# A Mamba block on 8 cores: one of four convolution taps moves from GpSimd to ScalarE

**Trace summary.** The page is one execution under the profiler, slowest core; times in us unless marked ns, Lnnn a source line. Parts: engine busy times, 40 slices in busy tenths (PEclk is TensorE's granted clock), DMA queues, the critical chain, the costliest instruction groups (busy, mean ns, idle before and its releaser), DMA issues.

```text
span 1886.6 us, 34399 instructions; the slowest of 8 cores (1878.4 to 1886.6 us)
## 1 busy us (share of the span) xinstructions
PE 1391.5 (74%) x9057; PEld 727.5 (39%) x9057; DVE 1732.0 (92%) x1615; ACT 1324.9 (70%) x2353; POOL 1011.5 (54%) x855
## 2 busy tenths in 40 slices
PE   6777687777867777787868687777876677676665
PEld 3343344333444443343434343343443333333322
DVE  6568989998999999999999999999999999999973
ACT  6488688887677778787667777788676566655532
POOL 2323488885557777875456877877352332333102
PEclk9898888988988989888989889998988678777788
DMA  9545454654433333333523333351512111011101
GB/s 166 88 79 115 73 91 90 109 102 94 90 70 57 68 72 77 73 76 79 99 34 68 71 73 79 63 109 30 101 24 57 40 29 45 16 40 29 51 1 45
DMA packets 93067, 130.76 MB, mean 69 GB/s; under 512 B 33108, under 2 KB 55892, under 8 KB 92884
## 3 DMA queue, kind: packets, MB, share of 16 engines
q0 software_dynamic: 34992, 73.84, 25.4%
q1 hardware_dynamic: 57892, 54.73, 9.7%
HBM read 179.30 MB, written 23.07 MB: 107 GB/s over the span
## 4 chain that ended last, share of the span: by engine, by line
PE 28%; DVE 27%; issue 19%; ACT 14%; POOL 9%; DMA 1%; DVEq 1%; ACTq 0%; POOLq 0%; SPq 0%
DVE hl L1235 18%; PE psX L740 6%; ACT da L1017 6%; PE psG L658 5%; PE psG L645 4%; PE psY L756 4%; DVE hm L1247 4%; PE psG L685 3%; DVE st L1185 3%; PE psG L723 3%; POOL cacc L466 2%; POOL lnb L463 2%; ACT L1017 1%; POOL mb L472 1%; POOL l L472 1%
## 5 line engine op out<-in xcount | busy, mean ns | idle before, releaser
L1017 ACT ACTIVATE da<-dtt,pa 128x512 f32<-128x512 f32 x1024 | 720.1, 720 | 394.5 <-DVE hl L1235 392.7
L1235 DVE TENSOR_TENSOR_SCAN hl<-da,hcol,psX 128x512 bf16<-128x512 f32 x768 | 924.0, 1259 | 20.7 <-PE psX L740 16.8
L740 PE MATMUL psX<-diagB,wT 128*128 128x128 bf16 x4096 | 439.9, 236 | 394.3 <-DVE hl L1235 376.1
L740 PEld LDWEIGHTS psX<-diagB,wT 128*128 128x128 bf16 x4096 | 306.5, 105 | 661.3 <-issue 582.3
L756 PE MATMUL psY<-hm,ident_sb 128*128 128x512 bf16 x1024 | 440.9, 431 | 2.5 <-DVE hl L1235 1.9
L1247 DVE TENSOR_TENSOR hm<-hl,crep 128x2048 bf16<-128x2048 bf16 x256 | 365.0, 1426 | 0.2 <-DVE hl L1235 0.2
L1235 DVE TENSOR_TENSOR_SCAN hl<-da,psX 128x512 bf16<-128x512 f32 x256 | 294.3, 1200 | 57.7 <-PE psX L740 42.8
L443 POOL TENSOR_TENSOR dtt<-dtt,sp 128x512 f32<-128x512 f32 x64 | 82.2, 1285 | 311.5 <-ACT sp L1006 311.0
L645 PE MATMUL psG<-hT,win 128*128 128x512 bf16 x896 | 245.6, 424 | 2.1 <-ACT sp L1001 1.1
L466 POOL TENSOR_TENSOR cacc<-cacc,lnb 128x512 f32<-128x512 f32 x144 | 200.4, 1392 | 22.2 <-POOL lnb L463 1.3
L463 POOL TENSOR_SCALAR lnb<-craw,wcol 128x512 f32<-128x512 f32 x144 | 138.1, 959 | 24.7 <-POOL cacc L466 16.4
(11 more groups left out here) (139 smaller groups left out, 1692.0 us busy)
## 6 DMA issues: line engine op xcount, KB each, us to landing
win<-w_in POOLq DMA_DIRECT2D x112, 256.0 KB, 4.8
wdt<-w_dt POOLq DMA_DIRECT2D x64, 256.0 KB, 4.8
wxr<-w_x POOLq DMA_DIRECT2D x28, 512.0 KB, 5.7
xr<-x SPq DMA_DIRECT2D x20, 512.0 KB, 5.6
d_sz<-zst SPq DMA_DIRECT2D x64, 128.0 KB, 2.4
szl<-d_sz SPq DMA_DIRECT2D x64, 128.0 KB, 3.3
y<-fb SPq DMA_DIRECT2D x14, 512.0 KB, 3.4
d_yg<-ygs SPq DMA_DIRECT2D x48, 128.0 KB, 1.9
```

What stands on the lines that cost most here:

```text
L740: mm = e.matmul(psX[g % NX][:, q * 128:(q + 1) * 128], wT[:, p * CH + q * 128:p * CH + (q + 1) * 128], diagB[:, s * CH + q * 128:s * CH + ...
L1017: e.activation(da[:, b:b + CH], dtt[:, p * CH:(p + 1) * CH], AF.Exp, scale=pa[:, it * 16 + s:it * 16 + s + 1]).then_inc(ac_da.sem, ac_da.u ...
L1235: e.tensor_tensor_scan(hl[:, q * CH:(q + 1) * CH], da[:, b:b + CH], psX[g % NX][:, 0:CH], init, ALU.mult, ALU.add).then_inc(v_ss.sem, v_ss ...
```

**Timings so far.**

| quantity | value |
|---|---|
| median of 3 runs | 1886.21 us |
| the profiled execution | 1888.1 us |
| its span, slowest core (range of the 8 cores) | 1886.6 us (1878.4 to 1886.6) |
| VectorE (DVE) busy | 1732.0 us, 92% |
| TensorE (PE) busy | 1391.5 us, 74% |
| ScalarE (ACT) busy | 1324.9 us, 70% |
| GpSimd (POOL) busy | 1011.5 us, 54% |
| chain that ended last | PE 28%, DVE 27%, issue 19%, ACT 14%, POOL 9% |

**Computes.**

```python
xz = inputs @ W_in                       # 1024 -> 2 x 2048
x, z = jnp.split(xz, 2, axis=-1)
x = lax.conv_general_dilated(x, conv_w, window_strides=(1,), padding=[(D_CONV - 1, 0)], ...,
                             feature_group_count=D_INNER) + conv_b      # 4 causal taps per channel
x = jax.nn.silu(x)
dt_in, Bm, Cm = jnp.split(x @ W_x, [D_MODEL, D_MODEL + D_STATE], axis=-1)
dt = jax.nn.softplus(dt_in @ W_dt + b_dt)
y = _selective_scan(x, dt, -jnp.exp(A_log), Bm, Cm, D)   # state = exp(dt*A)*state + dt*B*x, 16 states
out = (y * jax.nn.silu(z)) @ W_out
# around it: x = x + layernorm(out), and then x = x + layernorm(ffn(layernorm(x))), one expert picked
```

**Modification.** For chunks 1 to 3 ScalarE now also writes `cacc` with the tap of the newest token (weight 3), straight from the bank after the raw copy, as it did for chunk 0 already. GpSimd's plain first tap is gone; it adds the other three taps (weights 0 to 2), each a tap and a sum. The number of sums stays three. The wait for the SiLU that last read the buffer of `cacc` moves from GpSimd to ScalarE's raw copy.

```diff
--- before.py
+++ after.py
@@ -454,17 +454,14 @@
             raw, a = conv_slots(c, j)
             t = ctap[:, 0:CH]
             e.wait_ge(ac_g.sem, ac_g.of("xz", c, "x", j))
-            if c > 0:
-                e.wait_ge(ac_silu.sem, ac_silu.of(*divmod(n - 2, NT)))
-            e.tensor_scalar(a, raw[:, 0:CH], wcol[:, j * 4:j * 4 + 1], 1.0, ALU.mult, ALU.mult).then_inc(
-                po_cv.sem, po_cv.up("tap", c, j, 0))
-            for k in range(1, 4):
-                e.wait_ge(po_cv.sem, po_cv.n)
+            for k in range(3):
+                if po_cv.n:
+                    e.wait_ge(po_cv.sem, po_cv.n)
                 e.tensor_scalar(t, raw[:, k:k + CH], wcol[:, j * 4 + k:j * 4 + k + 1], 1.0, ALU.mult,
                                 ALU.mult).then_inc(po_cv.sem, po_cv.up("tap", c, j, k))
                 e.wait_ge(po_cv.sem, po_cv.n)
                 e.tensor_tensor(a, a, t, ALU.add).then_inc(
-                    po_cv.sem, po_cv.up("conv", c, j) if k == 3 else po_cv.up("sum", c, j, k))
+                    po_cv.sem, po_cv.up("conv", c, j) if k == 2 else po_cv.up("sum", c, j, k))
 
         def pool_norm(e, key, dst, src, o):
 
@@ -913,13 +910,13 @@
             n = c * NT + j
             if c > 0:
                 conv_done(e, *divmod(n - 1, NT))
+                e.wait_ge(ac_silu.sem, ac_silu.of(*divmod(n - 2, NT)))
             elif j >= 4:
                 conv_done(e, 0, j - 4)
                 e.wait_ge(ac_silu.sem, ac_silu.of(0, j - 4))
             e.copy(raw[:, 0:3], tails[:, j * 3:j * 3 + 3]).then_inc(ac_silu.sem, ac_silu.up("halo", c, j))
             e.copy(raw[:, 3:3 + CH], ps[:, 0:CH])
-            if c == 0:
-                e.activation(conv_slots(c, j)[1], ps[:, 0:CH], AF.Identity, scale=wcol[:, j * 4 + 3:j * 4 + 4])
+            e.activation(conv_slots(c, j)[1], ps[:, 0:CH], AF.Identity, scale=wcol[:, j * 4 + 3:j * 4 + 4])
             e.wait_ge(ac_silu.sem, ac_silu.of("halo", c, j))
             e.copy(tails[:, j * 3:j * 3 + 3], ps[:, CH - 3:CH]).then_inc(ac_g.sem, ac_emptied(*key))
```

**Forecast.** The prediction took the kernel to be bound by VectorE's chain of scans, with GpSimd's taps off that path. It summed 1886.2 - 2 + 4 - 3.5 = about 1884.7 us, range 1878.5 to 1891.

**Outcome.** New time over old: 0.9975, so close to no change.

The change took the kernel from 1886.53 us to 1883.04 us (medians of 11 executions each, run on the same chip). The ratio is 0.9975, with a 95% interval of 0.9966 to 0.9983: faster by a quarter of a per cent. A second measurement, beside the last experiment, gave 0.9977 (0.9966 to 0.9988).

A forecast was written before the change was run, and what follows sets the result against it.

The forecast's parts named there:

- within 0.2% of before: Whole kernel: time within 0.2% of the kernel before, chance 0.50, against 0.32 for faster and 0.18 for slower.
- GpSimd's 45 us less give back some 1.6 us at the product, perhaps 3, at 0.036 us for each us of its work: Product hm on VectorE: less contention with GpSimd gives back about 1.6 us, perhaps 3 if later stages lose more.
- the 2 us in the sum: Product hm on VectorE: the gain from GpSimd's relief, entered in the sum as -2 us.
- A tenth to a sixth of ScalarE's 33 us is exposed, 3 to 5 us: ScalarE after the raw copy: its added tap holds back bank and next exponential, mostly hidden, 3 to 5 us exposed.
- A shorter convolution lets the loads of win and wv be issued earlier, which takes back 3 to 4 us at the psX waits: Loads behind the convolution: issued up to 0.9 us earlier, taking back 3 to 4 us at the psX waits.
- If a third of ScalarE's 33 us lands on the scans, 1895 us: Scans, through da and the late bank: strongest contrary case, with GpSimd's relief worth 2 us; slower had chance 0.18.
- The two terms that didn't come about, 4 and -3.5 us: ScalarE's exposed tap, adding 4 us, and earlier loads of win and wv at the psX waits, taking back 3.5 us.
- the product's term: Product hm on VectorE: less contention with GpSimd, entered in the sum as -2 us.

The follow-up runs named there:

- the last experiment: The change, with GpSimd's first tap of a convolution waiting only for the raw copy, so its chain starts earlier: 1892.59 us, ratio 1.0027 to the kernel before.

**Why the time fell, and why the prediction named the wrong reason.**

The kernel went from 1886.5 to 1883.0 us (ratio 0.9975). The forecast was 1884.7 us, range 1878.5 to 1891. The time lies in the range and on the side of the point. But "within 0.2% of before" had been held the likeliest case, with a chance of 0.50, and the gain is 0.25%; and the steps of the sum did not hold.

**The cause.** VectorE's scans and products (`hm`, 128x2048 bf16 with two inputs) follow each other with little idle time (2% in one stretch with convolutions, 8% in the densest). A product that starts while GpSimd runs a tap, a sum or the product for dt waits until that operation is all but ended; what it takes above 1.195 us, its undisturbed time, is called its hold. The change moved GpSimd's operations against the products: a product took 1.42 us on average before and 1.40 us after in the mean of eight cores, 4.6 us less hold a core over 256 products (57.9 to 53.3 us), against 1.4 us more idle time. It is where the work lies in time, not how much there is:

- With exactly the change's operations on every engine, but GpSimd's chain of taps and sums no longer starting behind ScalarE's tap, and so earlier (by the median 0.24 us after the raw copy in place of 0.88), the kernel took 1892.6 us, against 1882.7 us for the change on the same chip. In the stretches in which chunks 1 to 3 are convolved, the convolution's sums held products for 24.9 us a core in the first and 2.5 us in the second.
- With the tap taken off GpSimd and nothing added to ScalarE, it took 1887.5 us (ratio 1.0003): 45 us of GpSimd's work gone, no gain that can be measured, holds up from 57.9 to 62.5 us.
- With a tap's work put back on GpSimd behind each convolution of the change, it took 1880.4 us (0.9970), as fast as the change.
- With GpSimd's last sum for an output tile (`fb` plus `xr`, 128x1024) cut in halves, the same work, the kernel before took 1881.6 us (0.9967), with 7.0 us less hold. The change took 1880.2 us (0.9951, with an interval that meets the change's own) and had 9.7 us less hold.

ScalarE's tap therefore does two things. It computes, and in the change it delays GpSimd's shorter chain so that the product at an item's end goes first. Neither does this alone: with ScalarE's tap added to the kernel before and GpSimd's chain left as long as it was, the convolution's sums held products for 11.4 us a core, where it was 6.4. The change gave back most of what it won. Holds met while GpSimd was issuing a load of weights went from 12.0 to 1.8 us a core, and holds by the convolution's sums from 6.4 to 2.5; but products now ran into the 2.35 us sum of `fb` and `xr`, 4.6 to 11.9 us. Which holds go and which come was read from the traces; apart from that last sum no run moved them one by one.

**Step by step.**

- *"GpSimd's 45 us less give back some 1.6 us at the product, perhaps 3, at 0.036 us for each us of its work."* Failed, and this is the main miss. The contention was rightly seen, but taken as a rate on the amount of work. The relief alone made the holds longer by 4.6 us. The relief was also smaller than 45 us: GpSimd's busy time fell by 31 us, as products stretched its sums. That the holds fell by 4.6 us in the change, in the direction of the 2 us in the sum, has the other reason given above.
- *"A tenth to a sixth of ScalarE's 33 us is exposed, 3 to 5 us."* Failed. ScalarE's tap added alone to the kernel before gave 1885.6 us, ratio 0.9997 (0.9981 to 1.0012), and its trace had 76.3 us of VectorE's idle time where the kernel before had 79.8. The room was read rightly (22.7 us of waits for scans in the dense stretch, of which 13.8 are left), and it was enough.
- *"A shorter convolution lets the loads of win and wv be issued earlier, which takes back 3 to 4 us at the psX waits."* Failed. The scans' waits ended by `psX` on the slowest core were 16.8 + 42.8 = 59.6 us before and 18.2 + 44.5 = 62.7 us after (25.4 us of each lie before the first scan). Loads were not what these waits hung on: TensorE waited 1.0 us for `win` in the whole span before, and 1.3 us after. From the end of the raw copy to the end of the convolution the change took 9.9 us on average and the kernel before 10.5, so it ended 0.5 us earlier, not 0.9, in part because the chain now starts behind ScalarE's tap. In the two runs in which it took 9.2 us (the relief alone) and 9.1 us (the chain started earlier), the waits for `psX` from 200 us on, 29.4 us a core before and 30.6 us in the change, were 26.1 and 25.2 us. But they were 21.1 us with ScalarE's tap alone, where the convolution took 10.8 us; so its end isn't all that sets them, and what does stays open. GpSimd's later operations do come near the path the other way: with two extra ones behind each convolution TensorE waited 2.26 us for `wv` in one place, VectorE then 0.77 us for `mb`, and the kernel took 1895.7 us (1.0039).
- *"If a third of ScalarE's 33 us lands on the scans, 1895 us."* Did not happen: ScalarE's tap alone cost nothing that can be measured.

The two terms that didn't come about, 4 and -3.5 us, all but cancelled in the sum. That left the product's term, which was right in sign by chance, so the nearness of 1884.7 to 1883.0 us is luck.

**Not settled.** The two halves of the change do not add up: ScalarE's tap alone gave 0.9997 and GpSimd's relief alone 1.0003, together they gave 0.9975. Re-dealt collisions would look like this, and no model here says ahead of a run which products will be held. But it holds for the slowest core alone. In the mean of the eight cores, over the timed executions, ScalarE's tap alone was 4.1 us below the kernel before, the relief alone 1.4 us and the change 4.3 us. Much of what the metric shows between these kernels is how far the slowest core lies above the mean, and no run explains that spread.

TensorE's clock also has a part. Its granted clock was 0.93 and 0.91 after in the two windows of the profile, 0.89 before in both, but VectorE's idle time, through which a faster TensorE would have to act, did not fall. At group 12 of item 12 of chunk 1 the scan waited 1.0 to 1.9 us on seven of eight cores before, and on none after. The windows around it in the kernel before and the kernel after (PEclk is the third number from the end):

```profile
876.00:884.00 8.00, 6.92 (x26) 3.01 (x27) 6.30 (x6) 5.75 (x11) 0.00 (x0) 0.59 0.32 98
```

```profile
876.00:884.00 8.00, 7.14 (x51) 3.84 (x50) 8.00 (x8) 6.67 (x14) 3.81 (x2) 1.00 0.63 150
```

TensorE had waited for the last SiLU of the chunk just before, for 2.2 us in both. Before, its clock was at the lower level (1.2 GHz) for nearly all of what followed, and eight projection matmuls took 3.57 us; after, it stayed at 2.4 GHz and they took 1.89 us. In the run with a tap's work put back, which is as fast as the change, all eight cores have that wait again, so it doesn't carry the result.

**What to carry to other kernels.**

When VectorE and GpSimd are both busy, look at each slow operation of VectorE in the timeline and name the GpSimd operation that was under way. What counts is what is under way when the critical engine issues, and how long it still runs, so short operations on GpSimd can be better than a long one of the same total, as with the sum in halves. Work added to an engine with room can pay by delaying another one; work taken away can cost. Before crediting a gain of a quarter of a per cent to less work, run each half of the change by itself, and run once with the same work and another start.

**What the runs showed of the hardware.**

The product `hm` has two inputs in SBUF. Its hold is as long as the rest of GpSimd's operation. In the traces of four kernels (before, after, GpSimd's relief alone, and the chain started earlier; eight cores each) the sum `fb` plus `xr` held 240 products: with 1.58 us of it left on average the product was lengthened by 1.47 us, each time by the rest less 0.11 us. The same holds for `wv` (0.59 us left, 0.48 us longer, 377 times) and for dt's sum (181 times, 0.48 and 0.38). It holds for a tap, with a single tensor input, as well: with 0.2 us or more of one left, 425 products were lengthened by that rest less 0.11 to 0.13 us (0.47 and 0.35 us on average). One in the trace of the change:

```profile
779.52 0.69 POOL L460 TENSOR_SCALAR lnb<-craw,wcol 128x512 f32<-128x512 f32 x1 [0.17 <-POOL cacc L463]
779.73 1.56 DVE L1244 TENSOR_TENSOR hm<-hl,crep 128x2048 bf16<-128x2048 bf16 x1
```

The other way round, a product that began no later than 0.1 us after a tap had begun was not held, and the tap was.

This agrees with the Trainium skill, "SBUF — State Buffer", section "Who interferes with whom", which says that VectorE and GpSimd share a pair of ports under an exclusive lock, that a VectorE operation with two inputs in SBUF contends with a GpSimd instruction that reads SBUF, and, of VectorE's two-port modes, that the first to issue keeps the pair for its whole instruction while the other blocks. Products that start while GpSimd issues loads can go against the order of issue: the one at 766.76 us of the kernel before, which took 2.98 us, had started 0.61 us ahead of the sum for dt and waited for it all the same. No run here says why.

What was not expected: GpSimd's long normalization holds the product only through its first 1.07 us. It takes 3.77 us in 1417 of 1536 cases. In the trace of the kernel whose chain starts earlier, and then in that of the change:

```profile
806.76 3.78 POOL L471 TENSOR_SCALAR fb<-fb,st 128x1024 f32<-128x1024 f32 x1
807.15 1.88 DVE L1246 TENSOR_TENSOR hm<-hl,crep 128x2048 bf16<-128x2048 bf16 x1
```

```profile
880.77 3.77 POOL L469 TENSOR_SCALAR fb<-fb,st 128x1024 f32<-128x1024 f32 x1
...
881.82 1.23 DVE L1244 TENSOR_TENSOR hm<-hl,crep 128x2048 bf16<-128x2048 bf16 x1
```

The first product starts 0.39 us into the operation and is lengthened by 0.69 us; the second starts 1.05 us into it and is lengthened by 0.03 us; hold and offset add up to 1.07 or 1.08 us in both. In the same four kernels `mb`'s normalization was met 384 times, 1.95 us after its start and with 1.82 us left, and lengthened the product by 0.01 us. If the operation kept the ports for its whole instruction, as the lock would have it, those products would have been held for some 1.7 us, and the one at 881.82 us for 2.6 us. The measurement decides: the long normalization holds the product at its start alone. What it does in the other 2.7 us no run here shows.
